# Two cross-attention layers and their MLPs for eight sequences: phases joined token pair by token pair

### What is the reference?

```python
# layer 0: 16 heads of 128, one extra key/value (bias_k, bias_v) per head
h = layer_norm(x);  x = x + cross_attention(h, ctx, wq1, wk1, wv1, wo1, ...)
h = layer_norm(x);  x = x + cross_attention(h, ctx, wq2, wk2, wv2, wo2, ...)
h = layer_norm(x);  x = x + gelu(h @ w_fc1 + b_fc1) @ w_fc2 + b_fc2      # 512 -> 2048 -> 512
# layer 1: 16 heads of 32, latents = x, keys and values from [ctx, x], masked over ctx
a = softmax(where(mask, q(x) @ k([ctx, x]) / 32, -inf)) @ v([ctx, x])
o = rmsnorm(a @ out_w + out_b + x)
return x + gelu_tanh(o @ mlp_w1 + mlp_b1) @ mlp_w2 + mlp_b2
```

### Which lines change?

The hand-written offsets of the phases are replaced by a schedule of segments. Each segment lists its jobs in TensorE's order; Y is a transpose of the context, L of a layer norm's result, X of the residual, Q, K, V, T, C and O are the attention jobs, F and G the first and second layer of an MLP round. The last steps of an attention phase now carry the first norm and projections of the next phase for the pair that is finished, the first MLP round takes pair 1's norm between its jobs, and the last MLP round before layer 1 makes the transposes X for the pair that is finished. The two groups of layer 1 run as one sequence of eight units, and its end carries pair 0's norm and the first two jobs of the next MLP. In the last MLP round of the first half (`MLP_CTX`) the second layer of a pair follows its first layer, and the next half's context is transposed between the two. To make this possible the Gelu result has a buffer of its own (`gel`, no longer `xn`), the weight set is loaded and split in four pieces instead of three, loads of x and ctx and the output stores are issued by SyncE pair by pair or tile by tile, and the two halves are no longer a hardware loop but are written out. The jobs' matmuls are the same in number and shape.

```diff
+Q, K, T, V, C, O = ([(kind, 0, k) for k in range(4)] for kind in "QKTVCO")
+STEP = Q[:2] + K[:2] + T[:2] + [V[0], C[0]] + T[2:] + [V[1], C[1]] + O
+def late_step(p):
+    return (K[:2] + T[:2] + [V[0], C[0]] + T[2:] + [V[1], C[1]] + each("L", p) + O[:2] + Q[:2] + O[2:])
+LAST = T[:2] + [C[0]] + T[2:] + [C[1]] + O[:2] + each("L", 0) + O[2:]
+PRO = each("Y", 0) + K[:2] + [V[0]] + each("Y", 1) + [V[1]] + each("L", 0) + Q[:2]
+PRO_NEXT = K[:2] + V[:2] + each("L", 0) + Q[:2]
+F0, F1, G0, G1J = each("F", 0), each("F", 1), each("G", 0), each("G", 1)
+MLP_IN = F0 + each("L", 1) + G0[:3] + F1 + G0[3:] + G1J
+MLP_IN2 = MLP_IN[2:]
+MLP_MID = F0 + F1 + G0 + G1J
+MLP_L1 = F0 + F1 + G0 + G1J[:2] + each("X", 0) + G1J[2:] + each("X", 1)
+MLP_CTX = F0 + each("Y", 0) + G0 + F1 + each("Y", 1) + G1J
...
+    plan = [("q", 0, 0), ("k", 0, 0), ("v", 0, 0), ("v", 0, 1), ("q", 0, 1), ("s", 0, 0), ("s", 0, 1), ("k", 0, 1)]
+    for u in range(UNITS):
...
+    return plan + [("c", u, G1 - 1)] + each("L", 0) + [("x", u, 1)] + F0[:2] + [("o", u, 0), ("o", u, 1)]
...
+    for h in range(HALVES):
+        n0 = h * W_HALF
+        put(1, Seg("pro", PRO_NEXT if h else PRO, h, n0, scores=B_STEP))
+        for a in range(2):
+            n = n0 + a * HP
+            put(1, Seg("step", late_step(1), h, n, phase=a, p=0, late=True, scores=B_STEP))
+            put(HP - 1, Seg("step", STEP, h, n, phase=a, p=1, scores=B_STEP),
+                Seg("step", STEP, h, n + 1, phase=a, p=0, scores=B_STEP))
+            if a == 0:
+                put(1, Seg("step", late_step(0), h, n + HP - 1, phase=1, p=1, late=True, scores=B_STEP))
+            else:
+                put(1, Seg("last", LAST, h, n + HP - 1, phase=2, p=1))
+        n = n0 + SET_MLP
+        put(1, Seg("mlp_in", MLP_IN, h, n, phase=2))
+        put(FG - 2, Seg("mlp", MLP_MID, h, n + 1, phase=2))
+        put(1, Seg("mlp_l1", MLP_L1, h, n + FG - 1, phase=2))
+        xs = segs[-1][1][0]
+        put(1, Seg("l1", L1_JOBS, h, n0 + SET_L1, phase=3, scores=UNITS * G1, src=xs))
+        n = n0 + SET_MLP2
+        put(1, Seg("mlp_in", MLP_IN2, h, n, phase=4))
+        put(FG - 2, Seg("mlp", MLP_MID, h, n + 1, phase=4))
+        put(1, Seg("mlp_ctx" if h < HALVES - 1 else "mlp_end",
+                   MLP_CTX if h < HALVES - 1 else MLP_MID, h, n + FG - 1, phase=4))
...
+            load_ctx(0, 0, xn)
+            load(WK, None, 0)
+            load_pa(None, 0)
+            load(WV, None, 0)
+            load_x(0, 0)
+            load_ctx(0, 1, res[:, TP:NT, :])
+            load(WQ, None, 0)
+            load(WO, None, 0)
+            sp.wait_ge(ring_full, pro.job(("Y", 1, 3)) + 1)
+            alone(sp)
+            load_x(0, 1)
+            with sp.Fori(1, W_HALF - 1) as n:
+                load_set(n, n)
+            sp.wait_ge(ring_full, only("mlp_in", 0, 4).job(("L", 1, 3)) + 1)
+            alone(sp)
+            load_ctx(1, 0, xn)
+            load_set(W_HALF - 1, W_HALF - 1)
+            load_set(W_HALF, 0)
+            end = only("mlp_ctx", 0)
+            sp.wait_ge(ring_full, end.job(("Y", 0, 3)) + 1)
+            alone(sp)
+            load_ctx(1, 1, xn)
+            for p in range(NP):
+                store(0, p, end)
+                sp.wait_ge(out_st[p], 16 * TP)
+                alone(sp)
+                load_x(1, p)
...
+            def step(s, i):
+                p, n = s.p, s.set(i)
+                q = 1 - p
+                if not s.late:
                     if p == 1:
+                        pe.wait_ge(w_lo[WQ], n + 2)
+                    q_jobs(s, i, q)
+                if p == 1:
+                    pe.wait_ge(w_lo[WK], n + 2)
+                if s.late and s.phase == 0:
+                    pe.wait_ge(ring_free, s.begin() + 4)
+                k_jobs(s, i, q)
+                p_transposes(s, i, 0)
+                p_transposes(s, i, 1)
+                if p == 1:
+                    pe.wait_ge(w_lo[WV], n + 2)
...
+                b = [s.score(j, i) for j in range(B_STEP)]
+                if s.late:
+                    ln_transposes(s, q, ln_of(s, q))
+                    if p == 0:
+                        pe.wait_ge(w_lo[WO], n + 1)
+                    pe.wait_ge(ring_free, s.job(C[1], i) + 5)
+                    output(s, i, 0)
+                    output(s, i, 1)
+                    pe.wait_ge(tmp_done, s.stage(("L", q, 3)) + 3)
                     if p == 1:
+                        pe.wait_ge(w_lo[WQ], n + 2)
+                    q_jobs(s, i, q)
+                    pe.wait_ge(ring_free, s.job(Q[1], i) + 5)
+                    scores(b[0], 0)
+                    scores(b[1], 1)
+                else:
+                    pe.wait_ge(ring_free, s.job(K[1], i) + 5)
+                    scores(b[0], 0)
+                    scores(b[1], 1)
+                    if p == 0:
+                        pe.wait_ge(w_lo[WO], n + 1)
+                    pe.wait_ge(ring_free, s.job(C[1], i) + 5)
+                    output(s, i, 0)
+                    output(s, i, 1)
+                    scores(b[2], 2)
+                output(s, i, 2)
+                if s.late:
+                    scores(b[2], 2)
+                else:
+                    scores(b[3], 3)
+                output(s, i, 3)
+                if s.late:
+                    scores(b[3], 3)
+            def last(s):
+                for c in range(2):
+                    p_transposes(s, None, 2 * c)
+                    p_transposes(s, None, 2 * c + 1)
+                    pe.wait_ge(ring_free, s.job(T[2 * c + 1]) + 5)
+                    if c == 0:
+                        pe.wait_ge(tmp_done, s.stage0() + 2)
+                    context(s, None, c, 1)
+                pe.wait_ge(ring_free, s.job(C[1]) + 5)
+                output(s, None, 0)
+                output(s, None, 1)
+                ln_transposes(s, 0, ln_of(s, 0))
+                output(s, None, 2)
+                output(s, None, 3)
+            def mlp(s, i):
+                n = s.set(i)
+                if s.order[0] == ("F", 0, 0):
+                    pe.wait_ge(w_lo[WQ], n + 1)
+                    pe.wait_ge(w_lo[WK], n + 1)
+                for e in s.order:
+                    kind, p, k = e
+                    if kind == "F":
+                        if s.kind == "mlp_in" and k == 0:
+                            pe.wait_ge(tmp_done, (s.stage(("L", 1, 3)) + 3) if p else s.stage0() + 2)
+                        proj_t(s, i, e, w1, k, hT, pair(p))
+                    if kind == "L":
+                        if k == 0:
+                            pe.wait_ge(xn_done, ln_of(s, 1) + 1)
+                        from_xn(s, e)
+                    if kind == "Y":
+                        if k == 0:
+                            pe.wait_ge(ctx_ld[p], 16 * (s.h + 2))
+                        from_xn(s, e)
+                    if kind == "X":
+                        if k == 0:
+                            pe.wait_ge(ring_free, s.job(("G", p, 3), i) + 5)
+                        from_res(s, e)
+                    if kind == "G":
+                        if (p, k) == (0, 0):
+                            pe.wait_ge(w_lo[WV], n + 1)
+                            pe.wait_ge(w_lo[WO], n + 1)
+                        if k == 0:
+                            pe.wait_ge(ring_free, s.job(("F", p, 3), i) + 5)
...
```

More of the change, by code:

```diff
@@ L87, with each @@
 W_HALF = 2 * HP + FG + SG + FG
+SETS = HALVES * W_HALF
+SET_MLP, SET_L1, SET_MLP2 = 2 * HP, 2 * HP + FG, 2 * HP + FG + SG
+WQ, WK, WV, WO = range(4)
 PHASES = 5
 LN_HALF = 8
-assert J_ATT % 4 == 0 and J_HALF % 4 == 0 and J_SG % 4 == 0 and J_BODY % 4 == 0
-Q0, Q1, K0, K1, T0, T1, V0, C0, T2, T3, V1, C1, O0 = range(13)
-LT0, LT1, LC0, LT2, LT3, LC1, LO0 = range(7)
+def each(kind, p, n=4):
+    return [(kind, p, k) for k in range(n)]
+Q, K, T, V, C, O = ([(kind, 0, k) for k in range(4)] for kind in "QKTVCO")
@@ L122, in l1_plan @@
[L122 to L146, removed]
+            nu, nh = u + (h + 2) // G1, (h + 2) % G1
@@ L149, in build, with only @@
+SEGS = schedule()
+def only(kind, h, phase=None):
+    found = [s for _, group in SEGS for s in group if s.kind == kind and s.h == h and phase in (None, s.phase)]
+    assert len(found) == 1
+    return found[0]
 def build(nc, x, ctx, mask, wsets, packs, vrows, prows, lnps, latents, out):
@@ L241, in build @@
         lat_st = [sem(f"lat_st{p}") for p in range(NP)]
-        lat_ld = sem("lat_ld")
+        lat_ld = [sem(f"lat_ld{p}") for p in range(NP)]
         out_st = [sem(f"out_st{p}") for p in range(NP)]
@@ L293, in _, with load @@
[L293 to L298, removed]
+            def load(g, n, src):
+                if n is not None:
+                    sp.wait_ge(w_lo[g], n)
+                sp.dma_start(w_raw[:, g * 1024:(g + 1) * 1024], wsets[src, :, g * 1024:(g + 1) * 1024]).then_inc(ld[g], 16)
+                if g == WV:
+                    sp.dma_start(vr_raw[:, :], vrows[src].partition_broadcast(P)).then_inc(ld[g], 16)
+                if g == WO:
```

(223 more changed lines are left out.)

1429 lines of the change are left out of this document (708 added, 721 removed).

### Where does the old version spend its time?

The page is one execution under the profiler, slowest core; times in us unless marked ns, Lnnn a source line. Parts: engine busy times, 40 slices in busy tenths (PEclk is TensorE's granted clock), DMA queues, the critical chain, the costliest instruction groups (busy, mean ns, idle before and its releaser), DMA issues.

```text
span 3852.4 us, 59765 instructions
## 1 busy us (share of the span) xinstructions
PE 3509.7 (91%) x19904; PEld 3021.7 (78%) x19904; DVE 1957.8 (51%) x3584; ACT 1731.7 (45%) x3649; POOL 1340.6 (35%) x1389
## 2 busy tenths in 40 slices
PE   6999979999989898979969999799998898989798
PEld 5888878888868677767858888688887786867676
DVE  4544455444442585763254445454444426857632
ACT  3444434444433475753334444344443335757533
POOL 4333333333322333342233333333433322333422
PEclk8999999999989898989989999899999998989899
DMA  2111101111111201002221111011101111010112
GB/s 99 44 41 33 49 25 33 44 41 33 49 33 49 62 18 33 23 28 66 71 72 33 49 30 44 25 44 33 49 30 44 33 60 51 22 37 18 29 61 71
DMA packets 55971, 164.70 MB, mean 43 GB/s; under 512 B 20576, under 2 KB 20576, under 8 KB 48032
## 3 DMA queue, kind: packets, MB, share of 16 engines
q1 hardware_dynamic: 45792, 125.55, 10.5%
q0 software_dynamic: 10048, 37.55, 3.3%
HBM read 142.10 MB, written 8.39 MB: 39 GB/s over the span
## 4 chain that ended last, share of the span: by engine, by line
PE 72%; issue 10%; DVE 7%; POOL 5%; ACT 3%; DMA 2%; POOLq 0%; DVEq 0%; ACTq 0%
PE ring L964 58%; PE ring L986 6%; PE ring L1186 3%; PE scores L964 2%; PE scores L1166 2%; PE scores L1168 1%; DVE arena L676 1%; POOL w_lo L329 1%; ACT arena L507 1%; DVE nm L696 1%; POOL arena L346 1%; POOL probs L361 1%; DVE arena L922 1%; ACT probs L517 1%; ACT arena L641 1%
## 5 line engine op out<-in xcount | busy, mean ns | idle before, releaser
L964 PE MATMUL ring<-w_hi,arena 128*128 128x512 f32 x2176 | 732.8, 401 | 36.1 <-DVE arena L676 22.1
L329 POOL TENSOR_TENSOR w_lo<-w_raw,w_hi 128x1024 fp32r<-128x1024 f32 (+1 forms) x163 | 499.1, 3062 | 450.7 <-ACT w_hi L499 449.3
L361 POOL TENSOR_SCALAR probs<-probs,rc 128x256 f32<-128x256 f32 (+1 forms) x768 | 412.8, 555 | 446.6 <-DVE rc L702 446.3
L517 ACT ACTIVATE probs<-scores,nms 128x257 f32<-128x257 f32 (+1 forms) x768 | 411.5, 544 | 329.6 <-DVE nms L698 326.5
L986 PE MATMUL ring<-ident,probs 128*128 128x128 f32 x2368 | 363.8, 305 | 178.2 <-DVE probs L730 66.9
L964 PEld LDWEIGHTS ring<-w_hi,arena 128*128 128x128 f32 x2176 | 413.2, 190 | 141.0 <-DVE arena L676 35.7
L964 PE MATMUL ring<-hT_hi,w_hi 128*128 128x512 f32 (+1 forms) x1280 | 478.9, 374 | 17.3 <-DVE arena L830 17.3
L692 DVE TENSOR_TENSOR res<-ring,res 128x512 f32<-128x512 f32 x416 | 287.6, 691 | 381.1 <-PE ring L964 380.1
L964 PE MATMUL ring<-hT_lo,w_hi 128*128 128x512 f32 (+1 forms) x1280 | 475.6, 372 | 0.0
L964 PE MATMUL ring<-hT_hi,w_lo 128*128 128x512 f32 (+1 forms) x1280 | 474.9, 371 | 0.0
L986 PEld LDWEIGHTS ring<-ident,probs 128*128 128x128 f32 x2368 | 304.5, 158 | 216.1 <-issue 181.4
(11 more groups left out here) (97 smaller groups left out, 6320.1 us busy)
## 6 DMA issues: line engine op xcount, KB each, us to landing
w_raw<-wsets SPq DMA_DIRECT2D x53, 1024.0 KB, 4.7
w_raw<-wsets SPq DMA_DIRECT2D x106, 512.0 KB, 3.7
vr_raw<-vrows SPq DMA_DIRECT2D x53, 256.0 KB, 4.2
arena<-arena POOLq DMA_DIRECT2D x32, 256.0 KB, 3.2
probs<-ctx POOLq DMA_DIRECT2D x5, 1024.0 KB, 8.2
res<-x POOLq DMA_DIRECT2D x4, 1024.0 KB, 9.8
latents<-res POOLq DMA_DIRECT2D x4, 1024.0 KB, 8.6
arena<-arena POOLq DMA_DIRECT2D x32, 128.0 KB, 2.2
```

The lines of the kernel that those rows point to most:

```text
L329: ins = g.tensor_tensor(W[1][:, lo:lo + width], w_raw[:, lo:lo + width], f32(W[0][:, lo:lo + width]), ALU.subtract)
L361: ins = g.tensor_scalar(dst[:, q, :], dst[:, q, :], rc[:, j, q:q + 1], 1.0, ALU.mult, ALU.mult)
L517: ins = a_.activation(dst[:, q, :], S[sp][:, q, 0:width], ACT.Exp, bias=nms[:, j, q:q + 1], scale=scale, accum_out=rsum[:, j, q:q + 1])
L964: ins = t_.matmul(dst, lhs[a], rhs[b], start=(k == 0), stop=(k == n - 1))
```

### How long did it take before?

| | before |
|---|---|
| time, median of 3 runs | 3852.26 us |
| span of the profiled execution (its own time beside the runs) | 3852.4 us |
| TensorE (PE) busy | 3509.7 us, 91% |
| TensorE weight loads (PEld) busy | 3021.7 us, 78% |
| VectorE (DVE) busy | 1957.8 us, 51% |
| ScalarE (ACT) busy | 1731.7 us, 45% |
| GpSimd (POOL) busy | 1340.6 us, 35% |
| matmuls and transposes on TensorE | 19904 |
| chain that ended last | PE 72%, issue 10%, DVE 7%, POOL 5%, ACT 3%, DMA 2% |

### What was predicted before the run?

TensorE was taken to bound the kernel inside its phases, partly idle or at a lower clock at the seams. Steady work of 3433 us plus about 160 us that stays gave 3593 us; predicted 3590 us, range 3535 to 3670 us.

### Did it help?

Run time went down by 4.0%.

The changed kernel takes 3697.05 us (median of four, 3695.17 to 3704.53) against 3852.2 us: ratio 0.9601, interval 0.9588 to 0.9615. The forecast was 3590 us with a range of 3535 to 3670 us, so the direction held and the size did not: 155 us of gain where 262 us were expected.

The account below looks back on a forecast made before the run.

Parts of the forecast that it names:

- the rate of the steady stretches (3433 us): Whole kernel: all attention, MLP and layer 1 matmuls at steady rates, plus 384 transposes at about 45 us, together 3433 us.
- 160 us for the seams that would remain: Between phases: cold start, last store, layer 1's sequence ends and norm seams would still cost about 160 us.
- 33 us per half: Start and end of layer 1's sequence: few matmuls to hide the softmax, clock may dip, about 33 us per half.
- added work could hurt in layer 1: Layer 1: VectorE, busy 77.74 of 96 us, is the place where added work can hurt; no cost given.
- eight to ten norm seams at 4 to 6 us each: Norm seams: the chain statistics, rstd, normalise, transpose, split is still crossed once per pair, 4 to 6 us each.
- the steady rate for every attention step: Attention: 64 steps of 184 matmuls, priced at 585 in 97 us, take 1952 us.
- the danger of finer weight pieces: Attention steps: pieces coming late could lose 7 us in each of 64 steps, about 3880 us; GpSimd's load spoke against it.
- 40 us for the cold start: Kernel start: nothing can be overlapped there, so about 40 us stays.
- The last store, priced at 12 us: Kernel end: the last store stays, at 12 us.

### Why the prediction missed the size

The prediction priced every matmul at the rate of the steady stretches (3433 us) and added 160 us for the seams that would remain. The chip took 3697 us.

**The main cause of the gain, which held.** Idle time and low clock between phases were cut. Nearly all of the gain comes from layer 1 and its ends: 69 and 77 us per half by the two traces, 146 of 158 us. Undone together, the four orders there (the two head groups run as one sequence, the next weights' rounding spread over two units of eight heads, the earlier transposes and later values at the start, and the MLP's first norm among the last heads) took the kernel from 3697 back to 3815.6 us, that is 118.5 of the 155 us. In parts: the groups apart cost 26 us, the weights in one go on top of that another 37 us, the norm behind the last output alone 21.5 us, the start alone 14 us. The prediction named layer 1 only for what would be left there (33 us per half; the trace has about 25 and 17 us above the steady 45.8 us a unit) and did not say that most of the gain would come from it. It also warned that added work could hurt in layer 1, where VectorE is busy 77.74 of 96 us; the norm that VectorE now does among the last heads gained time there, since taking it out again cost 21.5 us.

**The step that failed: "eight to ten norm seams at 4 to 6 us each".** The prediction took nine or so passages of a pair's norm between two phases at some 5 us each, 45 us in all; this was too small more than threefold, in the number and above all in the size. The six attention steps that carry a norm took 45.2, 40.9, 45.1, 44.9, 40.7 and 45.1 us, where a plain step with 16 transposes more is worth about 32 us: 69 us over. The seam from attention to the MLP cost 42 us more than steady in the two halves together, the second half's prologue 23 us, the entry into the second MLP 14 us. That is 148 us, in thirteen passages of some 11 us. The seam between the attentions (584 matmuls: three steps and 32 transposes, about 94 us at the steady rate) took 126.0 us before and 117.4 us after: 32 us too long when the pipeline drained once for all tokens, and still 23 us now that the norm is passed once for each pair. Between a norm's transposes and the queries that need it, TensorE has only two outputs, 12 matmuls or 2.8 us, and the chain over VectorE, ScalarE and GpSimd to the remainders is longer. TensorE's timeline in one such step:

```profile
610.23 0.40 PE L1251 MATMUL ring<-w_hi,arena 128*128 128x512 f32 x1
613.80 0.79 PE L1251 MATMUL ring<-hT_hi,w_hi 128*128 128x512 f32 x1 [3.18 <-POOL hT_lo L463]
614.39 0.63 PE L1251 MATMUL ring<-hT_lo,w_hi 128*128 128x512 f32 x1
```

It waits 3.18 us for GpSimd's remainders, and then the matmuls take 0.63 us each instead of 0.39 us, in steps of 0.43 instead of 0.23 us: for the first 14 of the queries' matmuls the engine runs at the lower level of 1.2 GHz, 2.8 us more on top of the wait. This is the dearest of six such steps; in the other five the same wait of 3.2 us was followed by 7 to 10 slow matmuls, 1.4 to 1.7 us more. The Trainium skill ("TensorE: Matmul & The Clock Gate", section "The HAM clock gate") has it that the array falls to 1.2 GHz after idling and is released by activity; the trace agrees: the granted clock went from 1.00 to 0.50 at 613.0 us, inside the wait, and back at 619.9 us, while the queries ran. With all four outputs put between the transposes and the queries this wait fell from 6.3 to 0.6 us in two steps, but the scores then waited 5.3 instead of 0.6 us for the softmax, and the kernel took 3691.6 us: this order moved the wait and did not remove it. Whether another order within the step would hide the chain was not tried.

**A second step that failed: the steady rate for every attention step.** It was wrong for the steps of pair 0. The prediction took the danger of finer weight pieces to be GpSimd's, and as unlikely. It was ScalarE's, and small per step: two pieces of 1.05 us in a row ahead of the copy of the transposed probabilities made each plain step of pair 0 last 31.41 instead of 30.17 us, some 35 us in all 28. With one piece moved behind that copy the step took 30.5 us and the kernel 3672.0 us, 25 us less; what holds the other 0.3 us a step is not shown. ScalarE was busy only 43.84 of 97 us in such a stretch before the change, so its share gave no warning; what counted was the place in its queue.

**The start.** The 40 us for the cold start were right (42.6 us above steady), but the start is slower than before: to the end of the first full step it takes 113.4 us, before the change 104.7 us. VectorE's queue has the norm behind the values, and TensorE waits 11.1 us for it. VectorE in the first prologue:

```profile
36.30 0.38 DVE L932 BATCH_NORM_AGGREGATE mv<-stats 128x2 f32<-128x6 f32 x4
38.28 5.82 DVE L956 TENSOR_SCALAR probs<-res,mv,rstd 128x512 f32<-128x512 f32 x4 [1.61 <-POOL rstd L459]
```

With statistics and norm moved forward in both halves the kernel took 3680.9 us, 16 us less; the first prologue took 56.4 instead of 61.9 us. The last store, priced at 12 us, costs 3.4 us, where the end after the last matmul took 13.6 us before; the store now goes tile by tile, which no run separates.

**The place of the next context's transposes is worth nothing measurable.** With them after the last MLP round of the first half the kernel took 3698.5 us, with them between its layers 3697.05 us.

In sum, against the 3593 us that the prediction added up: the seams of norms 103 us more, the plain attention steps 32 us more (two of the 28 lie in the seams), the starts 3 us more; layer 1's ends 24 us less, the tail 9 us less, and a steady sum that was 21 us too high (30.5 us a step, where 30.17 us was the true figure). That is 84 of the 104 us. The other 20 us are not assigned one by one; the largest that the trace shows is 5 us in the round that holds the next context's transposes (53.2 us where 48 us would be steady).

What stays open: with the four orders of layer 1 put back, 36 us of the 155 us remained (39 us by the traces), and no run undid them. By the traces they are 44.6 us less at the attention's four norm seams, 10 us less at the tail and 27 us less in layer 1 (8 us at its start and 5 us at its end in each half), against 30 us more in the 24 plain steps of pair 0 outside the seams and 12 us more at the two starts.

### What carries over to other kernels?

Price a seam by its longest chain across engines and the matmul time that stands between its ends, not by a flat few microseconds. Cutting the tokens in two also doubles the number of crossings: here one crossing of 32 us became two of 11.5 us. Before overlapping phases, find which phase drains deepest; here layer 1 gave 146 us, while the attention's four seams gave 45 us that slower steps and starts took back again. And when a bulk job such as a weight's rounding is moved or cut up, look at what stands right behind it in that engine's queue.

### What did the runs show of the hardware?

- Six waits of 3.2 us for a norm's remainders were each followed by slow matmuls, in steps of 0.43 instead of 0.23 us: five cost another 1.4 to 1.7 us, one another 2.8 us. Of two waits of 3.4 us one was followed by seven or eight slow matmuls and the other by none. The mean granted clock went with the idle time: 0.947 before, 0.978 after, 0.957 with layer 1's orders put back.
- The same stretch of the same program comes out differently by when the clock falls. Layer 1's sequence in the two halves of one execution:

```profile
1277.66:1676.26 398.60, 372.57 (x2376) 310.23 (x2377) 307.77 (x566) 286.68 (x632) 177.84 (x228) 0.96 0.14 36
3119.45:3510.87 391.42, 365.65 (x2377) 304.14 (x2378) 307.31 (x566) 286.49 (x632) 177.92 (x228) 0.98 0.14 37
```

TensorE was idle for 26.0 and 25.8 us, so the 7 us lie in its busy time. The single times of the changed kernel point the same way: 3695.2 us at a mean clock of 0.978, 3704.5 us at 0.975.

- In the first prologue the norm's four operations on VectorE, 128x512 each, took 5.82 us together while GpSimd was writing remainders and weights: 1.49, 2.56, 1.48 and, with GpSimd's tensor work over, 0.53 us. The same operation with GpSimd idle took 0.53 to 0.55 us before the change and after it. The Trainium skill ("SBUF — State Buffer", section "Who interferes with whom") says that such a VectorE operation in a two-port mode and a GpSimd operation exclude each other at a shared pair of ports; the trace agrees with that much: each slow one lay beside a GpSimd operation on 128x512 or more. No run here took GpSimd's work away.
